# A power and one Newton step for GpSimd's inverse roots, an earlier division, and a later quarter of head scaling

## The chip, the cores and the metric

The kernel runs on one core of a Trainium2 chip. The metric is the device time of one execution in microseconds (us); lower is better. The core's engines work side by side and meet only at semaphores: TensorE (PE: matmuls, and PEld its weight loads), VectorE (DVE), ScalarE (ACT), GpSimd (POOL) and SyncE (SP), which issues most DMAs.

## The reference

The input is eight images x of 32 x 32 x 256 in fp32, that is 8 batches of 1024 tokens with 256 channels. Three residual layers follow each other.

```
x = x + L0_conv_ref(_gn(x), ...)            # group norm; q, k, v; per head layer norm of q and k; linear attention
t = t + L1_attn_ref(_ln_t(t), ...)          # layer norm; softmax attention, 8 heads of 32; output product and bias
t = t + L1_ffn_ref(_ln_t(t), ...)           # layer norm; gates by 8 Sinkhorn rounds; top 512 tokens per expert; 8 expert products
```

Each norm divides by a root: `(v - m) / sqrt(var + eps)`, or `rsqrt(var + eps)` for the heads. There are four kinds per batch: the group norm (one value per channel, a tile of 128x2), the norm of each head of q and k (128x128, done in two halves of 128x64), and the two layer norms over tokens (128x8 each, done in two halves of 128x4). GpSimd computes all these inverse roots. They are what the change rewrites.

## The kernel before

The program is a list of segments. Segment 0 computes only the *front* of batch 0: group norm, linear attention, layer norm and the projections for the softmax attention. Then follow eight segments; in the segment of batch b the softmax attention of batch b runs, and between its instructions lie the *store* steps of batch b-1 (output product "agg", residual, layer norm, gates) and the front steps of batch b+1. The last segments are filled with Sinkhorn rounds, the choice of tokens and the expert products; the tail after the last attention holds the rest of the experts.

The attention of a batch is 64 units (2 groups of heads x 4 blocks of 256 queries x 8 key tiles), taken in 32 pairs; one pair is one *slot* of the plan. Per unit PE makes scores (line 829), ACT takes the exponential into one of four `probs` buffers (L1123), PE multiplies with the values (L851), and DVE adds the probabilities of key tiles 1 to 6 into `prob_sum` (L1489). Four slots are one block. At its end PE turns `prob_sum` into row sums (`total`, L861), ACT copies the accumulator to `acc_sb` (L1113), DVE takes the reciprocal (L1474) and GpSimd multiplies: `divide`, L1156, which writes `attn_T` for agg.

Who waits for whom: an exponential reuses a buffer of `probs` only when DVE has added what was in it; the scores of unit u wait for the exponential of unit u-2; `total` waits for the last addition of its block. So a DVE that is late stops ACT and then PE.

Front and store steps are written down in one list, `order()`, and `spread()` deals them over the slots by their weights in `WORK`; `("rest", n)` leaves n slots empty. Each engine walks the same slots and does its own part of every step, in order, with no reordering afterwards. Steps with work on GpSimd are `gvar` (group norm), `head_stats` (inverse roots of the heads), `head_scale` (multiply q and k by them: quarters 0 to 2 on GpSimd, quarter 3 on DVE; in segment 0 quarters 2 and 3 on DVE), `front_stats` and `store_stats` (`row_deviations`: inverse roots for the layer norms), `resid` (residual plus bias), `pick` and `put` (indirect DMAs of the experts). In the plan of the middle segments slot 1 holds `store_stats` 0, slot 13 `head_stats` 1, slot 14 the last `resid` steps, `sumv`, `qT` and `head_scale` 2 and 3, and slot 17 the rest of `qT` and `dots`, which need all scaled heads.

`rsqrt()` is a first guess by integer arithmetic and three Newton steps of four instructions, 13 instructions. `Chain` puts a semaphore wait behind every one, so each begins only when the one before has ended. It is called 56 times.

Of the kernel before, what the change touches and what calls it, by code (L numbers as in the profile page):

```python
# [29 lines left out]
I32 = mybir.dt.int32  # L30
U32 = mybir.dt.uint32
ALU = mybir.AluOpType
# [3 lines left out]
P = 128  # L36
# [18 lines left out]
BLOCK_PAIRS = BLOCK_UNITS // 2  # L55
# [8 lines left out]
MAX_ROW = 3 * DH  # L64
RSQRT_SEED = 0x5F3759DF
SAFE_SCORE = 64.0
# [18 lines left out]
def order(attend, front, store):  # L85
# [14 lines left out]
             ("head_scale", 1), ("head_stats", 1), ("rest", 1), ("resid", 6), ("resid", 7), ("sumv",), ("qT", 0, 0),  # L100
             ("qT", 1, 0), ("head_scale", 2), ("head_scale", 3), ("rest", 3), ("qT", 0, 1), ("qT", 1, 1), ("dots",),
             ("rest", 1), ("lin", 0), ("lin", 1), ("lin", 2), ("lin", 3), ("front_stats", 0), ("lin", 4),
# [10 lines left out]
    part = {k: "store" for k in store_part} | {k: "attend" for k in attend_part} | {"rest": "rest"}  # L113
# [63 lines left out]
def hybrid_kernel(nc, x, w0, q_gamma, q_beta, k_gamma, k_beta, w1, wagg, bagg, wgate, wexp, out):  # L177
# [7 lines left out]
    with ExitStack() as ctx:  # L185
        def sb(name, shape, dt=F32):
            return ctx.enter_context(nc.sbuf_tensor(name, shape, dt))


        ident = sb("ident", [P, P])  # L190
        ones = sb("ones", [P, P])
        gn_mean = sb("gn_mean", [P, P])
        head_mask = sb("head_mask", [P, P])
        head_ones = sb("head_ones", [P, P], F32R)
        w0_sb = sb("w0_sb", [P, CH, 3 * C])
        w1T = sb("w1T", [P, CH, 3 * C])
        waggT = sb("waggT", [P, CH, C])
        bias = sb("bias", [P, C])
        gate_w = sb("gate_w", [P, CH, E])
        gb = sb("gb", [P, 4])  # L200
        flip = sb("flip", [P, P])
        first_token = sb("first_token", [P, B], I32)
        first_token_f = sb("first_token_f", [P, B])

        x_sb = sb("x_sb", [P, T, C])

        setup_sems = ExitStack()
        with setup_sems:
            build_setup(nc, locals())

        phase = ExitStack()
        with phase:
            build_attention(nc, phase, locals())


def build_setup(nc, env):
# [4 lines left out]
    with ExitStack() as ctx:  # L221
# [33 lines left out]
        def _(pool):  # L255
# [4 lines left out]
            pool.memset(flip[:, :], 0.0).then_inc(filled, 1)  # L260
            pool.wait_ge(filled, 5)
            pool.affine_select(out=ident[:, :], in_=ident[:, :], compare_op=ALU.not_equal, fill=1.0,
# [70 lines left out]

def rsqrt(pool, link, v, y, half):

    link(pool.tensor_scalar(y.bitcast(I32), v.bitcast(I32), -0.5, float(RSQRT_SEED), ALU.mult, ALU.add))
    for _ in range(3):
        link(pool.tensor_tensor(half, y, y, ALU.mult))
        link(pool.tensor_tensor(half, half, v, ALU.mult))
        link(pool.tensor_scalar(half, half, -0.5, 1.5, ALU.mult, ALU.add))  # L340
        link(pool.tensor_tensor(y, y, half, ALU.mult))

# [307 lines left out]
def build_segments(nc, env, segments, routing, first_x_loaded, shifted_by_max):  # L650
# [18 lines left out]
    (gates, col, col_r, row, row_r, slot_token, slot_gate, work, picked, picked_T, best, best_f, best_i, lists,  # L669
     from_first, chosen_f, expert_w, flip, first_token_f, tokens, out_rows) = (env[k] for k in (  # L670
        "gates col col_r row row_r slot_token slot_gate work picked picked_T best best_f best_i lists from_first "
        "chosen_f expert_w flip first_token_f tokens out_rows").split())
    squared_order = [x[1:] for x in order(True, True, True) if x[0] == "square"]
# [72 lines left out]
    with nc.Block() as block:  # L746
# [399 lines left out]
        def _(pool):  # L1146
# [16 lines left out]
            def row_deviations(h, n):  # L1163

                part = slice(T // 2 * h, T // 2 * (h + 1))
                pool.wait_ge(s["moments_ready"], n + 1)
                link(pool.tensor_scalar(ln_v[:, part], mv[:, part, 1], LN_EPS, None, ALU.add))  # L1167
                rsqrt(pool, link, ln_v[:, part], ln_r[:, part], ln_h[:, part])
                negative_product(ln_b[:, part], mv[:, part, 0], ln_r[:, part])
                pool.sem_inc(s["row_r_ready"], 1)  # L1170

            def step(seg, st):
# [6 lines left out]
                elif kind == "gvar":  # L1179
                    await_read(pool, seg, "gvar")  # L1180
                    rsqrt(pool, link, small[:, 4, :], small[:, 5, :], small[:, 6, :])
                    pool.sem_inc(s["channel_r_ready"], 1)
# [11 lines left out]
                elif kind == "head_stats":  # L1194
                    pool.wait_ge(s["head_v_ready"], 2 * seg.fronts + at[0] + 1)
                    part = slice(T // 2 * at[0], T // 2 * (at[0] + 1))
                    rsqrt(pool, link, *(m[:, part, :].rearrange("p t h -> p (t h)") for m in (ss, hr, hh)))
                    pool.sem_inc(s["head_r_ready"], 1)
# [34 lines left out]
            for n, slot in enumerate(plan):  # L1233
                k = slot.pair
                if units and k is None and n and plan[n - 1].pair == pairs - 1:
                    divide(units // T - 1)
                for st in slot.steps:
                    step(*st)
                if k and k > BLOCK_PAIRS and k % BLOCK_PAIRS == 1:
                    divide(k // BLOCK_PAIRS - 1)  # L1240
            for d in range(len(routing.duos) - PICKED, len(routing.duos)) if routing else ():
# [289 lines left out]
```

## Time and profile before

| | us |
|---|---|
| median of 3 runs | 1671.87 (1669.99 to 1672.63) |
| the profiled execution | 1671.7 |
| its span in the profile | 1669.4 |
| mean granted TensorE clock | 0.909 of full speed |

| engine | busy us | share of the span | instructions |
|---|---|---|---|
| PE | 1407.5 | 84% | 10311 |
| DVE | 1061.7 | 64% | 2037 |
| ACT | 870.3 | 52% | 1251 |
| POOL | 583.6 | 35% | 1142 |

Busy shares are means over the whole run. Stretches differ: segment 0 lies at about 22 to 125 us, the first attention segment at 125 to 299 us, six middle segments of about 174 us each from 299 to 1340 us, the last attention segment up to 1480 us, then the tail. In the timeline a row begins with start and length in us, and an entry in square brackets says how long the engine stood idle before it and what released it. In a view by windows PEclk is the granted TensorE clock, 1.00 being 2.4 GHz and 0.50 being 1.2 GHz.

### The profile page before, as it was taken

To read this page: it belongs to the slowest core of one execution; us is meant where nothing else is said; L and a number is where in the kernel's file an instruction comes from. 1 tells how busy PE (TensorE), PEld (TensorE's weight loads), DVE (VectorE), ACT (ScalarE), POOL (GpSimd) and SP (SyncE) were. 2 spreads that over 40 slices of the span, in tenths; PEclk is the share of its full clock that TensorE was granted. 3 is DMA by queue.
4 is the path that set the end of the run, shared out by engine and by line. 5 is a ranking of instruction groups with operands and counts; after the bars stand their busy time and mean duration, and the time that the engine had idled before them with its cause. 6 is when DMAs were issued, how large, how long until landed. Compare 5 with 4: busy or idle time off the path is not lost.

```text
span 1669.4 us, 27948 instructions
## 1 busy us (share of the span) xinstructions
PE 1407.5 (84%) x10311; PEld 931.8 (56%) x10311; DVE 1061.7 (64%) x2037; ACT 870.3 (52%) x1251; POOL 583.6 (35%) x1142
## 2 busy tenths in 40 slices
PE   5678899898989898989898889889888988877763
PEld 3445556566556555565656565556555555555542
DVE  3326776657675857476756766676559698963831
ACT  1336656565656565656565656666554555631110
POOL 1401520453033413441235214520452013364774
PEclk7889999999989998999899999999899996996786
DMA  2033004400350035002600171006200360143452
GB/s 69 26 86 79 1 26 109 119 14 26 83 146 14 27 75 153 14 1 64 178 26 2 30 185 52 1 27 142 94 6 2 70 196 26 45 146 107 146 154 86
DMA packets 66013, 119.05 MB, mean 71 GB/s; under 512 B 10321, under 2 KB 46162, under 8 KB 65874
## 3 DMA queue, kind: packets, MB, share of 16 engines
q1 hardware_dynamic: 56640, 92.04, 20.6%
q0 software_dynamic: 8192, 25.17, 4.9%
q8 instruction: 84, 1.38, 0.3%
q14 instruction: 55, 0.45, 0.1%
q10 hardware_dynamic: 1042, 0.01, 0.0%
HBM read 29.11 MB, written 33.55 MB: 38 GB/s over the span
## 4 chain that ended last, share of the span: by engine, by line
PE 50%; DVE 19%; issue 11%; POOL 10%; ACT 7%; SPq 1%; DMA 1%; ACTq 0%; POOLq 0%; DVEq 0%
PE shared L873 29%; PE acc L851 8%; PE scores L829 8%; DVE prob_sum L1489 7%; ACT probs L1123 3%; PE shared L868 2%; POOL out_dram L1228 2%; PE acc L861 2%; DVE acc_sb L1474 2%; ACT rows L1030 1%; PE acc L848 1%; DVE best_i L1406 1%; DVE bn L1249 1%; DVE work L1408 1%; DVE lin_out L1255 1%
## 5 line engine op out<-in xcount | busy, mean ns | idle before, releaser
L1123 ACT ACTIVATE probs<-scores 128x1024 f32<-128x1024 f32 x512 | 515.8, 1024 | 290.0 <-PE scores L829 146.5
L1489 DVE TENSOR_TENSOR prob_sum<-prob_sum,probs 128x512 f32<-128x512 f32 x640 | 427.2, 726 | 0.0
L829 PE MATMUL scores<-query_stack,key_stack 96*128 96x256 f32 x2048 | 347.5, 309 | 44.6 <-ACT probs L1123 40.8
L829 PEld LDWEIGHTS scores<-query_stack,key_stack 96*128 96x128 f32 x2048 | 281.0, 197 | 124.4 <-ACT probs L1123 76.0
L851 PE MATMUL acc<-probs,v_all 128*32 128x256 f32 x4096 | 302.5, 404 | 0.0
L1156 POOL TENSOR_TENSOR attn_T<-acc_sb 128x256 f32<-128x256 f32 x64 | 57.3, 895 | 429.8 <-DVE acc_sb L1474 417.6
L873 PE MATMUL shared<-w_sb,chan 128*128 128x512 f32 (+1 forms) x512 | 193.0, 515 | 5.0 <-DVE chan L1310 5.0
L851 PEld LDWEIGHTS acc<-probs,v_all 128*32 128x32 f32 x4096 | 118.0, 114 | 118.1 <-issue 48.0
L873 PE MATMUL shared<-chan,w1T 128*128 128x512 f32 x256 | 128.9, 629 | 9.4 <-DVE lo L1359 6.4
L873 PEld LDWEIGHTS shared<-w_sb,chan 128*128 128x128 f32 x512 | 93.5, 196 | 64.7 <-issue 58.2
L1489 DVE TENSOR_TENSOR prob_sum<-probs 128x512 f32<-128x512 f32 x128 | 87.3, 723 | 59.1 <-PE acc L861 45.4
L1474 DVE RECIPROCAL acc_sb<-acc_sb 128x256 f32<-128x256 f32 x64 | 111.6, 1744 | 19.2 <-ACT acc_sb L1113 18.3
L1359 DVE TENSOR_TENSOR lo<-shared,hi 128x512 fp32r<-128x512 f32 x64 | 44.1, 689 | 100.3 <-ACT hi L1076 100.3
L873 PE MATMUL shared<-waggT,attn_T 128*128 128x256 f32 x256 | 81.1, 457 | 28.6 <-DVE resid L1255 17.1
L1167 POOL TENSOR_SCALAR ln_v<-mv 128x4 f32<-128x4 f32 x32 | 13.4, 418 | 260.2 <-DVE mv L1267 258.7
L1325 DVE TENSOR_REDUCE ss<-v_all 128x16 f32<-128x512 f32 x64 | 43.6, 682 | 84.0 <-ACT v_all L1065 83.4
L873 PE MATMUL shared<-lo,hi 128*128 128x256 f32 x256 | 83.7, 486 | 11.9 <-DVE chan L1444 4.0
L1058 ACT ACTIVATE lo<-shared 128x512 f32<-128x512 f32 x64 | 38.2, 597 | 104.9 <-PE shared L873 104.9
L1106 ACT ACTIVATE hi<-shared 128x512 f32<-128x512 f32 x32 | 19.1, 597 | 123.9 <-PE shared L991 123.9
L1076 ACT ACTIVATE hi<-shared 128x512 fp32r<-128x512 f32 x64 | 38.2, 597 | 77.0 <-PE shared L873 77.0
L873 PEld LDWEIGHTS shared<-chan,w1T 128*128 128x128 f32 x256 | 45.8, 197 | 58.2 <-issue 43.1
L873 PEld LDWEIGHTS shared<-waggT,attn_T 128*128 128x128 f32 x256 | 51.7, 220 | 47.5 <-issue 20.9
(168 smaller groups left out, 2047.6 us busy)
## 6 DMA issues: line engine op xcount, KB each, us to landing
query_stack<-hi SPq DMA_DIRECT2D x128, 128.0 KB, 2.5
key_stack<-hi SPq DMA_DIRECT2D x128, 128.0 KB, 2.5
x_sb<-in_x_dram SPq DMA_DIRECT2D x8, 1024.0 KB, 5.9
key_stack<-lo SPq DMA_DIRECT2D x64, 128.0 KB, 2.5
query_stack<-lo SPq DMA_DIRECT2D x64, 128.0 KB, 2.5
out_dram<-resid SPq DMA_DIRECT2D x16, 512.0 KB, 4.2
tokens_scratch<-resid SPq DMA_DIRECT2D x16, 512.0 KB, 5.1
tokens_scratch<-rows SPq DMA_DIRECT2D x16, 512.0 KB, 3.0
```

The source lines that it names most:

```text
L829: last = pe.matmul(score_ps[u % 2][:, QB * r:QB * (r + 1)], key_stack[stack, HG * g + r, P * kt:P * (kt + 1)], query_stack[stack, HG * g + ...
L851: last = pe.matmul(acc[DH * r:DH * (r + 1), 0:QB], v_all[:, g, kt, DH * r:DH * (r + 1)], p[:, QB * r:QB * (r + 1)], start=kt == 0, stop=kt ...
L861: last = pe.matmul(acc_ps[blk % 2][DH * r:DH * (r + 1), QB:2 * QB], ones[:, 0:DH], prob_sum[:, QB * r:QB * (r + 1)], start=False, stop=Tru ...
L873: last = pe.matmul(out, stationary, moving, start=j == 0, stop=j == len(pairs) - 1)
L1058: read(act.activation(qk0[:, at[0], :], ps[:, :], ACT.Copy), seg, *st)
L1076: act.activation(hi[:, j, BANK * h:BANK * (h + 1)].bitcast(F32R), ps[:, :], ACT.Copy) \
L1123: act.activation(probs[:, u % PROBS, :], score_ps[u % 2][:, :], ACT.Exp, scale=DH ** -0.5) \
L1156: pool.tensor_tensor(attn_T[:, g, QB * qb:QB * (qb + 1)], acc_sb[:, 0:QB], acc_sb[:, QB:2 * QB], ALU.mult).then_inc(s["attn_ready"], 1)
L1325: dve.tensor_reduce(ss[:, t, :], squares[:, t % 2, :].rearrange("p (h d) -> p h d", d=DH), AX.X, ALU.add).then_inc(s["squares_summed"], 1)
L1359: read(dve.tensor_tensor(lo[:, j, part].bitcast(F32R), ps[:, :], hi[:, j, part], ALU.subtract), seg, *st)
L1474: dve.reciprocal(acc_sb[:, QB:2 * QB], acc_sb[:, QB:2 * QB]).then_inc(s["recip_ready"], 1)
L1489: dve.tensor_tensor(total[:, part], probs[:, (u - 1) % PROBS, part] if kt == 1 else total[:, part], probs[:, u % PROBS, part], ALU.add).th ...
```

## The change

Three edits.

First, `rsqrt()` takes a power with exponent -0.5 (a two-input instruction of GpSimd; the exponent is read from a new 128x1 tile `minus_half`, repeated along the row) and one Newton step: 5 instructions in place of 13, each still behind a wait.

Second, where GpSimd divides a finished block, in the slot after the block's end, it now does so before the slot's steps instead of behind them.

Third, in `order()` the three empty slots that followed `head_scale` 3 are split, 1.5 ahead of it and 1.5 behind. In the plan of the middle segments `head_scale` 3 moves from slot 14 to slot 16, in the first attention segment from 12 to 14; `qT` 0,0 moves from the first to the second half of its slot. The steps behind keep their slots. Segment 0 has no empty slots and keeps its order.

```diff
-RSQRT_SEED = 0x5F3759DF
...
-             ("qT", 1, 0), ("head_scale", 2), ("head_scale", 3), ("rest", 3), ("qT", 0, 1), ("qT", 1, 1), ("dots",),
+             ("qT", 1, 0), ("head_scale", 2), ("rest", 1.5), ("head_scale", 3), ("rest", 1.5), ("qT", 0, 1), ("qT", 1, 1), ("dots",),
...
+            pool.memset(env["minus_half"][:, :], -0.5).then_inc(filled, 1)
...
-    link(pool.tensor_scalar(y.bitcast(I32), v.bitcast(I32), -0.5, float(RSQRT_SEED), ALU.mult, ALU.add))
-    for _ in range(3):
-        link(pool.tensor_tensor(half, y, y, ALU.mult))
-        link(pool.tensor_tensor(half, half, v, ALU.mult))
-        link(pool.tensor_scalar(half, half, -0.5, 1.5, ALU.mult, ALU.add))
-        link(pool.tensor_tensor(y, y, half, ALU.mult))
+    link(pool.tensor_tensor(y, v, minus_half[:, 0:1].to_broadcast(list(v.shape)), ALU.pow))
+    link(pool.tensor_tensor(half, y, y, ALU.mult))
+    link(pool.tensor_tensor(half, half, v, ALU.mult))
+    link(pool.tensor_scalar(half, half, -0.5, 1.5, ALU.mult, ALU.add))
+    link(pool.tensor_tensor(y, y, half, ALU.mult))
...
+                if k and k > BLOCK_PAIRS and k % BLOCK_PAIRS == 1:
+                    divide(k // BLOCK_PAIRS - 1)
                 for st in slot.steps:
                     step(*st)
-                if k and k > BLOCK_PAIRS and k % BLOCK_PAIRS == 1:
-                    divide(k // BLOCK_PAIRS - 1)
```

On DVE, in a middle segment around slots 13 to 17, the rows before are these (L743 is head scaling, L1337 the sum of values, L1474 the reciprocal, "prob_sum<-probs" the first addition of a block):

```order
L1331 TENSOR_SCALAR ss<-ss 128x64
L1489 TENSOR_TENSOR prob_sum<-prob_sum,probs 128x512 x4
L1337 TENSOR_SCALAR hi<-shared,gb 128x256
L1489 TENSOR_TENSOR prob_sum<-prob_sum,probs 128x512 x4
L743 TENSOR_TENSOR lo<-lo,hr 128x512 x2
L1489 TENSOR_TENSOR prob_sum<-prob_sum,probs 128x512 x2
L1489 TENSOR_TENSOR prob_sum<-probs 128x512 x2
L1474 RECIPROCAL acc_sb<-acc_sb 128x256
```

The same place in the changed kernel:

```order
L1331 TENSOR_SCALAR ss<-ss 128x64
L1489 TENSOR_TENSOR prob_sum<-prob_sum,probs 128x512 x4
L1337 TENSOR_SCALAR hi<-shared,gb 128x256
L1489 TENSOR_TENSOR prob_sum<-prob_sum,probs 128x512 x6
L743 TENSOR_TENSOR lo<-lo,hr 128x512 x2
L1489 TENSOR_TENSOR prob_sum<-probs 128x512 x2
L1474 RECIPROCAL acc_sb<-acc_sb 128x256
```

The two scaling instructions stood ahead of the block's last two additions and now stand behind them, ahead of the next block's first.

On GpSimd, the end of a middle segment's slot 1 before (L1156 is the division of the last block; the rows of the second and third Newton step stand above):

```order
L341 TENSOR_TENSOR ln_r<-ln_r,ln_h 128x4
L1160 TENSOR_TENSOR ln_b<-mv,ln_r 128x4
L1161 TENSOR_SCALAR ln_b<-ln_b 128x4
L1156 TENSOR_TENSOR attn_T<-acc_sb 128x256
L336 TENSOR_SCALAR small<-small 128x2
```

The same slot in the changed kernel (L337 is the power; the "x3" are the divisions of three blocks, the last of which is the one above):

```order
L1156 TENSOR_TENSOR attn_T<-acc_sb 128x256 x3
L1167 TENSOR_SCALAR ln_v<-mv 128x4
L337 TENSOR_TENSOR ln_r<-ln_v,minus_half 128x4
L338 TENSOR_TENSOR ln_h<-ln_r 128x4
L339 TENSOR_TENSOR ln_h<-ln_h,ln_v 128x4
L340 TENSOR_SCALAR ln_h<-ln_h 128x4
L341 TENSOR_TENSOR ln_r<-ln_r,ln_h 128x4
L1160 TENSOR_TENSOR ln_b<-mv,ln_r 128x4
L1161 TENSOR_SCALAR ln_b<-ln_b 128x4
L337 TENSOR_TENSOR small<-small,minus_half 128x2
```

The division left its place behind the inverse roots of `store_stats` 0 and stands ahead of them. In slot 13 it moves the same way past `head_stats` 1.

## Rows read from the trace of the kernel before

**Rows 1.** The page, the chain that ended last by engine.

```profile
PE 50%; DVE 19%; issue 11%; POOL 10%; ACT 7%; SPq 1%; DMA 1%; ACTq 0%; POOLq 0%; DVEq 0%
```

**Rows 2.** Waits, whole run: us in total, times, longest.

```profile
ACT rows L1030 <- POOLq L1170: 38.3, 10, 15.1
...
PEld acc L861 <- DVE prob_sum L1489: 34.0, 12, 4.2
...
PE shared L873 <- POOL attn_T L1156: 11.3, 6, 2.4
```

**Rows 3.** Timeline of a middle segment, slots 13 to 16.

```profile
715.92 0.61 POOL L336 TENSOR_SCALAR hr<-ss 128x64 int32<-128x64 int32 x1 [4.24 <-DVE ss L1331]
...
723.39 1.82 DVE L743 TENSOR_TENSOR lo<-lo,hr 128x512 f32<-128x512 f32 x2 [1.76 <-POOLq L1198]
...
725.13 2.34 DVE L1489 TENSOR_TENSOR prob_sum<-prob_sum,probs 128x512 f32<-128x512 f32 x2
...
727.53 0.88 PE L861 MATMUL acc<-prob_sum,ones 128*32 128x256 f32 x8 [3.98 <-DVE prob_sum L1489]
```

**Rows 4.** Chain of waits, 715.5 to 723.4 us, by line.

```profile
by line: issue 33.2%; POOL hh L339 20.9%; POOL hh L338 19.6%; POOL hh L340 17.7%; POOL hr L341 16.5%; POOL hr L336 7.8%; DVE ss L1331 1.8%; DVE lo L743 0.5%; POOLq L1198 0.3%
```

**Rows 5.** Windows: window, length, PE, PEld, DVE, ACT, POOL busy, PEclk, DMA, GB/s.

```profile
723.40:727.50 4.10, 0.15 (x2) 0.00 (x0) 4.07 (x4) 0.00 (x0) 4.02 (x4) 1.00 0.01 2
727.50:732.00 4.50, 4.47 (x36) 2.95 (x37) 3.48 (x3) 3.13 (x4) 1.89 (x2) 0.62 0.01 2
...
820.00:822.00 2.00, 1.48 (x4) 0.66 (x2) 0.69 (x3) 0.41 (x1) 1.42 (x8) 0.50 0.90 205
...
828.00:830.00 2.00, 2.00 (x18) 0.77 (x10) 2.00 (x5) 0.00 (x0) 0.00 (x0) 0.50 0.35 123
```

**Rows 6.** Timeline of a middle segment, slots 1 and 2.

```profile
819.66 1.82 PE L873 MATMUL shared<-waggT,attn_T 128*128 128x256 f32 x4 [2.22 <-DVE resid L1255]
...
822.33 0.72 POOL L1156 TENSOR_TENSOR attn_T<-acc_sb 128x256 f32<-128x256 f32 x1 [0.18 <-POOL ln_b L1161]
...
823.20 2.05 PE L873 MATMUL shared<-waggT,attn_T 128*128 128x256 f32 x4 [1.72 <-POOL attn_T L1156]
```

**Rows 7.** Timeline of segment 0, POOL's inverse roots and who waits.

```profile
25.08 0.19 POOL L338 TENSOR_TENSOR small<-small 128x2 f32<-128x2 f32 x1
...
26.18 0.19 POOL L338 TENSOR_TENSOR small<-small 128x2 f32<-128x2 f32 x1
...
55.08 0.24 POOL L336 TENSOR_SCALAR hr<-ss 128x64 int32<-128x64 int32 x1 [1.68 <-DVE ss L1331]
55.41 0.29 POOL L338 TENSOR_TENSOR hh<-hr 128x64 f32<-128x64 f32 x1
...
56.91 0.29 POOL L338 TENSOR_TENSOR hh<-hr 128x64 f32<-128x64 f32 x1
...
59.91 2.49 DVE L743 TENSOR_TENSOR lo<-lo,hr 128x512 f32<-128x512 f32 x4 [4.52 <-POOLq L1198]
...
80.44 2.07 ACT L1030 ACTIVATE rows<-lin_out,ln_b,ln_r 128x256 f32<-128x256 f32 x4 [15.13 <-POOLq L1170]
```

**Rows 8.** Lines, whole run: DVE's reciprocal and one addition.

```profile
L1474 DVE RECIPROCAL acc_sb<-acc_sb 128x256 f32<-128x256 f32 x64 | 111.6, 1744 | 19.2 <-ACT acc_sb L1113 18.3
...
L1255 DVE TENSOR_TENSOR resid<-shared,resid 128x256 f32<-128x256 f32 x64 | 26.8, 420 | 49.9 <-PE shared L873 49.1
```

**Rows 9.** Timeline: a GpSimd instruction beside four additions of DVE.

```profile
839.49 2.79 POOL L338 TENSOR_TENSOR ln_h<-ln_r 128x4 f32<-128x4 f32 x1
839.73 2.49 DVE L1489 TENSOR_TENSOR prob_sum<-prob_sum,probs 128x512 f32<-128x512 f32 x4
```

**Rows 10.** Timeline of the first attention segment, slot 12.

```profile
191.24 1.83 DVE L743 TENSOR_TENSOR lo<-lo,hr 128x512 f32<-128x512 f32 x2 [1.76 <-POOLq L1198]
```

**Rows 11.** Timeline of the tail, ScalarE behind `store_stats` 0 and 1.

```profile
1492.50 1.09 ACT L1030 ACTIVATE rows<-resid,ln_b,ln_r 128x256 f32<-128x256 f32 x2 [5.98 <-POOLq L1170]
...
1500.29 0.60 ACT L1030 ACTIVATE rows<-resid,ln_b,ln_r 128x256 f32<-128x256 f32 x1 [2.97 <-POOLq L1170]
```

More of the change, by code:

```diff
@@ L203, in hybrid_kernel @@
         first_token_f = sb("first_token_f", [P, B])
+        minus_half = sb("minus_half", [P, 1])
         x_sb = sb("x_sb", [P, T, C])
@@ L260, in _ @@
             pool.memset(flip[:, :], 0.0).then_inc(filled, 1)
-            pool.wait_ge(filled, 5)
+            pool.memset(env["minus_half"][:, :], -0.5).then_inc(filled, 1)
+            pool.wait_ge(filled, 6)
             pool.affine_select(out=ident[:, :], in_=ident[:, :], compare_op=ALU.not_equal, fill=1.0,
@@ L331, in __call__, with rsqrt @@
         self.engine.wait_ge(self.done, self.count)
-def rsqrt(pool, link, v, y, half):
-    link(pool.tensor_scalar(y.bitcast(I32), v.bitcast(I32), -0.5, float(RSQRT_SEED), ALU.mult, ALU.add))
-    for _ in range(3):
-        link(pool.tensor_tensor(half, y, y, ALU.mult))
-        link(pool.tensor_tensor(half, half, v, ALU.mult))
-        link(pool.tensor_scalar(half, half, -0.5, 1.5, ALU.mult, ALU.add))
-        link(pool.tensor_tensor(y, y, half, ALU.mult))
+def rsqrt(pool, link, minus_half, v, y, half):
+    link(pool.tensor_tensor(y, v, minus_half[:, 0:1].to_broadcast(list(v.shape)), ALU.pow))
[3 more added lines that the diff above has]
+    link(pool.tensor_tensor(y, y, half, ALU.mult))
 def build_attention(nc, ctx, env):
@@ L669, in build_segments @@
     (gates, col, col_r, row, row_r, slot_token, slot_gate, work, picked, picked_T, best, best_f, best_i, lists,
-     from_first, chosen_f, expert_w, flip, first_token_f, tokens, out_rows) = (env[k] for k in (
+     from_first, chosen_f, expert_w, flip, first_token_f, tokens, out_rows, minus_half) = (env[k] for k in (
         "gates col col_r row row_r slot_token slot_gate work picked picked_T best best_f best_i lists from_first "
-        "chosen_f expert_w flip first_token_f tokens out_rows").split())
+        "chosen_f expert_w flip first_token_f tokens out_rows minus_half").split())
     squared_order = [x[1:] for x in order(True, True, True) if x[0] == "square"]
@@ L1167, in row_deviations @@
                 link(pool.tensor_scalar(ln_v[:, part], mv[:, part, 1], LN_EPS, None, ALU.add))
-                rsqrt(pool, link, ln_v[:, part], ln_r[:, part], ln_h[:, part])
+                rsqrt(pool, link, minus_half, ln_v[:, part], ln_r[:, part], ln_h[:, part])
                 negative_product(ln_b[:, part], mv[:, part, 0], ln_r[:, part])
@@ L1180, in step @@
                     await_read(pool, seg, "gvar")
-                    rsqrt(pool, link, small[:, 4, :], small[:, 5, :], small[:, 6, :])
+                    rsqrt(pool, link, minus_half, small[:, 4, :], small[:, 5, :], small[:, 6, :])
                     pool.sem_inc(s["channel_r_ready"], 1)
@@ L1196, in step @@
                     part = slice(T // 2 * at[0], T // 2 * (at[0] + 1))
-                    rsqrt(pool, link, *(m[:, part, :].rearrange("p t h -> p (t h)") for m in (ss, hr, hh)))
+                    rsqrt(pool, link, minus_half, *(m[:, part, :].rearrange("p t h -> p (t h)") for m in (ss, hr, hh)))
                     pool.sem_inc(s["head_r_ready"], 1)
```

## The prediction, made before the changed kernel ran

> **What bounds the kernel now.** I read the page's busy shares first: PE is busy 84% of the span, GpSimd only 35%, so a change on GpSimd seems to touch nothing. The chain of work that ended last says otherwise: 10% of it, some 167 us, lies on GpSimd [rows 1]. The list of waits shows where. Four kinds of wait belong to this change: ScalarE's layer norm behind the inverse roots, PE's row sums (L861) behind DVE's last additions, PE's output product behind the division [rows 2], and DVE's head scaling behind `head_stats` [rows 3]. Then the timelines of those places.
>
> The place that comes six times, once per middle segment, is the end of slot 15. DVE stands idle for 1.76 us until `head_stats` 1 ends on GpSimd, scales its quarter in 1.82 us, and only then makes the block's last two additions, in 2.34 us; PE meanwhile waits 3.98 us at L861 [rows 3]. The chain of waits through 715.5 to 723.4 us is almost nothing but the thirteen dependent instructions of `rsqrt` and the gaps between them, counted as "issue" [rows 4]. In this window PE works 0.15 of 4.10 us, and in the 4.5 us behind it the granted clock is 0.62, though PE is busy for 4.47 us [rows 5]. So the stall is paid twice, as idle time and as a slow restart.
>
> The second place is slot 2: PE has waited 2.22 us for DVE and then 1.72 us more for `attn_T`, which GpSimd wrote at 822.33 us because `store_stats` 0 stood ahead of it [rows 6].
>
> **The change part by part.** All savings are set against the profiled execution, 1671.7 us (span 1669.4 and 2.3 around it), which agrees with the median 1671.87.
>
> *What the Newton steps free.* Undisturbed, one step of four instructions takes 1.50 us on 128x64 (55.41 to 56.91) and 1.10 us on 128x2 (25.08 to 26.18); I use 1.10 for 128x4 too [rows 7]. Two steps go: 3.0 and 2.2 us per call. The integer guess goes too, 0.33 us with its gap (55.08 to 55.41).
>
> *What the power costs.* No row shows one. Lower end: an ordinary two-input instruction, 0.29 us at 128x64 (L338). Per element GpSimd needs (0.72 - 0.29) / 192 = 2.2 ns [rows 6, 7]. The nearest row for a function that is more than one pass is DVE's reciprocal, 1744 ns against 420 ns for a two-input instruction of the same size, a factor of 4.2 [rows 8]. A power is at least two such functions and a product, so I take a factor of ten: 20 ns per element over a base of 0.2, that is 1.5 us at 128x64 and 0.3 us at 128x4 and 128x2. Upper end: 9 us at 128x64, twice the 4.8 us of the whole chain that it replaces (55.08 to 59.91). I choose 1.5 because only that value follows from a row for a function; both ends stay for the range.
>
> *Segment 0.* Nothing covers GpSimd here, and three calls are on the path: `gvar`; `head_stats` 1, for which DVE waits 4.52 us; and `front_stats` 0, behind 15.13 us of waiting on ScalarE [rows 7]. `head_stats` 0 ends long before it is needed, `front_stats` 1 lies under the first projections. Gain: 2.2 + (3.0 + 0.3 - 1.5) + 2.1 = 6.1 us.
>
> *Slots 13 to 17, six middle segments.* In the new order the last two additions follow the others directly. DVE was free at 721.63 (723.39 less its wait), so they end at about 724.0 even at the contended 2.34 us, and PE, which was ready at 723.55 (727.53 less 3.98), waits some 0.45. PE regains 3.5 us. Without the idle stretch I expect the clock to stay up, which gives back 4.5 x 0.38 = 1.7 us [rows 3, 5]. What is late next: scaling starts at 724.0 and ends by 725.8 if GpSimd has the roots; it began them at 715.92 and took 7.4 us until DVE went on at 723.39, 0.57 per instruction. Now it begins at about 717, behind the division that is ahead, and needs 1.5 for the power and 4 x 0.57 = 2.3 for the Newton step, so 720.8. That leaves 3.2 us of cover for the power. Queued behind the scaling are the next block's first additions and the reciprocal; they are late by 1.8 us, but the exponentials that need them feed scores behind `qT` and `dots` of slot 17, so PE does not see it. `qT` 0,1 itself wants the scaled heads at about 726.4, just after 725.8. Gain 3.5 + 1.7 = 5.2 us, six times: 31.2 us.
>
> *Slot 2, six middle segments.* The division now runs when the reciprocal is ready, some 6 us earlier, so PE's wait for `attn_T` goes: 11.3 us in six waits [rows 2]. The division's own 0.7 us delays `store_stats` 0, which is shortened by more. The 2.22 us wait for DVE ahead of it stays, and I assume that the clock still falls there.
>
> *First attention segment.* DVE's 1.76 us wait goes, but here the scaling stays inside a block of empty slots and goes on standing ahead of six of its additions [rows 10]. I count 1.5 us.
>
> *Tail.* Both `store_stats` of the last batch are waited for, 5.98 and 2.97 us on ScalarE [rows 11], and gates and Sinkhorn rounds follow. Two calls, 2.1 each: 4.2 us.
>
> *At nothing:* the memset of one column in the setup, `qT` 0,0 half a slot later (ScalarE and PE have other work there), and the calls whose readers are slots away. The DMAs of SP keep their order; GpSimd's picks and puts move only around a division of 0.7 us.
>
> Sum: 6.1 + 31.2 + 11.3 + 1.5 + 4.2 = 54.3 us. 1671.7 - 54.3 = 1617.4 us.
>
> One rule speaks against the change. A GpSimd instruction on a 128x4 tile took 2.79 us when four additions of DVE ran beside it, where 0.2 is usual: the two engines exclude each other [rows 9]. The Trainium skill ("SBUF — State Buffer", section "SBUF: two separate sides") says that the port they share is locked for a whole instruction, against DVE instructions with two SBUF inputs too. The trace agrees for GpSimd as the one that waits; a long GpSimd instruction that holds DVE is not in it.
>
> **The rivals.**
>
> *The power is long.* Before, DVE's additions slipped between thirteen short instructions. One power of P us would hold them for P, and the roots come late as well. At slot 13 DVE has its additions back to back with nothing to spare, so every us of P beyond 1.5 is lost at L861: the 5.2 us gained there, and the 1.9 us at slot 2, are used up at P = 1.5 + 5.2 = 6.7 even without harm at `head_stats` 0, with it at about 6. At the upper end of 9 us the block's six additions start at 726 and end at 730.6, so L861 is 3.1 us later than before; with some 5 us at `head_stats` 0 that is 8 us in each of seven attention segments, 56 us, and 8 us in segment 0, less 11 us from slot 2: about 1725 us. For it: the lock of rows 9, and that no row bounds P from above. Against it: the reciprocal's factor is only 4.2.
>
> *The stall moves on.* DVE works as much as before, and GpSimd beside it can stretch an addition from 0.62 us [rows 9] to 1.17 [rows 3]. If L861 still waits long enough for the clock to fall, a middle segment gains DVE's 1.76 us and little more, 2.4 instead of 5.2, and half of slot 2's gain is given back to DVE's wait: 54.3 - 17 - 5.6 = 32, so 1640 us. For it: DVE's additions are late at L861 twelve times in the run [rows 2], and only six of these are this place. Against it: at slot 16 PE has work ready that needs no addition.
>
> *The clock holds at slots 2 and 3 too.* The five windows of 2 us from 820 to 830 us, of which the first and the last are shown, hold 8 us of PE's work at a clock of 0.50 [rows 5]; if the shorter gap keeps the clock up, 4 us more come back in each of six segments: 1594 us. Against it: the clock falls right behind the 2.22 us wait [rows 6], which the change does not touch.
>
> *The change changes nothing* (the waits are replaced by others at once, as a busy share of 84% suggests): within 0.2% of 1671.7, which is about what a measurement can tell from no change.
>
> **How the numbers follow.** Forecast 0.56, stall moves on 0.19, clock holds 0.12, long power 0.10, nothing 0.03. The predicted time is the forecast's, 1617.4. The range takes in the clock's case and the moved stall with some room for a power of 3 to 4 us, and leaves out the long power: 1594 to 1650 us. Faster 0.87, same 0.03, slower 0.10.
>
> **What would show it.** In the new profile L337's mean at 128x64 near 1.5 us; no wait of DVE L743 for POOLq in the middle segments; L861's wait there under 1 us and a granted clock of 1.00 right behind it; no wait of PE L873 for `attn_T`; DVE's wait for the heads in segment 0 near 2.7 us; GpSimd's share of the chain down to about 4%; middle segments of about 167 us instead of 174. Wrong would be: L337 above 4 us, additions that grow longer beside it, or L861's wait found again one block later.

## The result and the profile after

The changed kernel takes 1698.3 us (median of 9 runs, 1697.9 to 1714.5) against 1669.0 of the kernel before in the same comparison (10 runs). The ratio is 1.019 [1.016, 1.021]: 29 us slower where 54 us faster was forecast, and outside the range. The profiled execution has a span of 1697.3 us, 27.9 more than before, so it can be used for the account.

First the price of the power. The trace's rows for line 337, by shape; the columns are count, then ns minimum/median/maximum:

```profile
L337 POOL TENSOR_TENSOR ln_r<-ln_v,minus_half x32: 1036/1317/1567, 85.0 to 1525.9; 128x4 f32<-128x4 f32 x32
L337 POOL TENSOR_TENSOR hr<-ss,minus_half x16: 10518/10550/10973, 41.9 to 1266.5; 128x64 f32<-128x64 f32 x16
L337 POOL TENSOR_TENSOR small<-small,minus_half x8: 725/726/1102, 24.6 to 1204.3; 128x2 f32<-128x2 f32 x8
```

At 128x64 it is 10.55 us, not 1.5: seven times the assumed price, and above the upper end of 9. From 2 to 64 columns it grows by (10550 - 726) / 62 = 158 ns per column. At 128x4 and 128x2 (1.3 and 0.73 us) it is dearer than the 0.3 assumed, but less than the guess and two steps that it replaces (2.5 us).

The chain of work that ended last, by engine, answers to [rows 1]; GpSimd's share went from 10% to 22%, not down to 4%:

```profile
PE 42%; POOL 22%; DVE 19%; issue 8%; ACT 6%; DMA 1%; SPq 1%; POOLq 0%; ACTq 0%; DVEq 0%
```

The waits after, for [rows 2] (us in total, times, longest):

```profile
DVE lo L743 <- POOLq L1198: 70.8, 8, 17.3
PE shared L868 <- POOL lo L743: 69.3, 15, 9.1
...
ACT rows L1030 <- POOLq L1170: 22.0, 10, 12.2
...
PE acc L861 <- DVE prob_sum L1489: 3.3, 5, 0.9
```

As forecast, L861 hardly waits any more, the wait for `attn_T` is gone (it has no row), and ScalarE's was nearly halved. In their place stand two others, 140 us together, where the kernel before had 16.9 us of VectorE's wait for the roots and no wait of PE for GpSimd's scaling. The timeline of the middle segment that [rows 3] shows, in the new program:

```profile
733.08 0.63 PE L868 MATMUL shared<-ident,lo 128*128 128x128 f32 x4 [1.56 <-POOL lo L743]
...
734.03 10.97 POOL L337 TENSOR_TENSOR hr<-ss,minus_half 128x64 f32<-128x64 f32 x1
...
734.93 3.68 DVE L1489 TENSOR_TENSOR prob_sum<-prob_sum,probs 128x512 f32<-128x512 f32 x6
...
735.06 1.12 PE L868 MATMUL shared<-ident,lo 128*128 128x128 f32 x4 [1.35 <-DVE hi L1337]
...
742.19 0.64 PE L861 MATMUL acc<-prob_sum,ones 128*32 128x256 f32 x8
...
746.59 1.82 DVE L743 TENSOR_TENSOR lo<-lo,hr 128x512 f32<-128x512 f32 x2 [7.97 <-POOLq L1198]
746.68 2.31 POOL L1192 TENSOR_TENSOR resid<-lin_out,bias 128x256 f32<-128x256 f32 x2 [0.18 <-POOL hr L341]
...
748.95 2.95 POOL L743 TENSOR_TENSOR lo<-lo,hr 128x512 f32<-128x512 f32 x2
...
751.11 1.02 ACT L1123 ACTIVATE probs<-scores 128x1024 f32<-128x1024 f32 x1 [6.88 <-DVE prob_sum L1489]
752.00 1.94 PE L868 MATMUL shared<-ident,lo 128*128 128x128 f32 x8 [7.16 <-POOL lo L743]
```

The reader is to see three things. DVE's six additions beside the power take 3.68 us, 0.61 each: the power does not hold them. In the whole run 56 additions begin and end inside one of the sixteen powers of 128x64, and none of them takes longer than 0.69 us. Next, the roots end 12.5 us after their start, at 746.5; DVE waits 7.97 us for them, GpSimd's own quarter (L743) comes behind two residual additions, and PE waits 7.16 us for that quarter. Last, PE waits already at 733.08 us, for a quarter that stands behind the power of `head_stats` 0; in the four windows of 2 us from 734 to 742 us the granted clock is 0.72, 0.50, 0.50 and 0.57. The windows behind the second power, with PE's busy time as the second number and the granted clock as the third from the end:

```profile
746.00:750.00 4.00, 0.00 (x0) 0.00 (x0) 3.42 (x4) 0.00 (x0) 3.74 (x5) 0.82 0.00 0
750.00:754.00 4.00, 2.00 (x12) 1.70 (x16) 4.00 (x4) 1.82 (x3) 2.95 (x3) 0.50 0.01 2
```

Slot 2 went the other way. For [rows 5, 6]:

```profile
838.16 0.73 POOL L1156 TENSOR_TENSOR attn_T<-acc_sb 128x256 f32<-128x256 f32 x1 [17.84 <-DVE acc_sb L1474]
...
842.14 1.99 PE L873 MATMUL shared<-waggT,attn_T 128*128 128x256 f32 x8 [2.22 <-DVE resid L1255]
```

```profile
842.00:844.00 2.00, 1.86 (x8) 1.44 (x8) 1.38 (x5) 1.77 (x3) 0.73 (x4) 1.00 0.86 199
844.00:846.00 2.00, 1.54 (x11) 1.05 (x14) 1.62 (x10) 0.21 (x1) 0.00 (x0) 1.00 0.92 254
```

PE still waits 2.22 us for DVE, but the 1.72 for `attn_T` behind it is gone, and the clock stays at 1.00, the upper of its two levels (2.4 GHz), where it had stood at 0.50 for some 10 us. Segment 0 and the tail, for [rows 7, 11]:

```profile
58.10 10.52 POOL L337 TENSOR_TENSOR hr<-ss,minus_half 128x64 f32<-128x64 f32 x1
...
70.21 2.50 DVE L743 TENSOR_TENSOR lo<-lo,hr 128x512 f32<-128x512 f32 x4 [17.34 <-POOLq L1198]
...
1522.37 1.09 ACT L1030 ACTIVATE rows<-resid,ln_b,ln_r 128x256 f32<-128x256 f32 x2 [4.65 <-POOLq L1170]
...
1528.83 0.60 ACT L1030 ACTIVATE rows<-resid,ln_b,ln_r 128x256 f32<-128x256 f32 x1 [2.01 <-POOLq L1170]
```

To book the difference I cut each trace at two marks on DVE, which each front has once: the write of `small` by L1317 (about slot 8) and L1345 (slot 17). In the middle segment of [rows 3] the first is at 691.23 before, and after it is this row:

```profile
704.25 0.16 DVE L1317 SCALAR_TENSOR_TENSOR small<-small 128x2 f32<-128x2 f32 x1
```

The table gives us against the kernel before in the profiled executions (in the last line the before kernel has 408.5 us from its last mark to its end). The last three columns are experiments told below. Two cautions: the last line holds the last attention segment besides the tail, and it came out 1.8 us shorter in a program whose marks all stood as before (the one with the spare powers); and the profiled execution of the last column was the longest of its four, 5.8 us above their median.

| stretch | forecast | after | small powers, 3 steps | small powers, 2 steps | the same, quarter back |
|---|---|---|---|---|---|
| start to the first attention segment's slot 8 | -6.1 | +5.2 | -7.0 | -8.0 | -8.2 |
| its slots 8 to 17 | -1.5 | +6.1 | -0.7 | -1.3 | -0.9 |
| slots 8 to 17, six later segments | -31.2 | +52.9 | +3.2 | -17.8 | -1.0 |
| slot 17 to slot 8 of the next, six | -11.3 | -32.2 | -24.6 | -22.5 | -14.2 |
| the end | -4.2 | -4.1 | -7.4 | -7.7 | -5.9 |
| sum | -54.3 | +27.9 | -36.5 | -57.3 | -30.2 |

The two powers of a middle segment both cost. From the segment's first mark to L861 at the end of slot 15 the changed kernel takes 37.94 us and the kernel with small powers and three steps 32.75, so `head_stats` 0 has cost 5.2 us by then (the waits of 1.56 and 1.35 us and the low clock behind them). `head_stats` 1 adds 3.5 us before slot 17, which is the growth of PE's wait there from 3.7 to 7.2. Together they are the 8.7 us between 47.1 and 55.8 in the table of roots below.

### The profile page after: what moved, and what is told of

Read it like the earlier page. It is cut to its first block, busy times and chain, and to the rows that moved or that the text cites. A ratio compares the mean times of both kernels' runs of the same rounds, so it can differ in the third digit from the quotient of the medians.

```text
span 1697.3 us, 27501 instructions
## 1 busy us (share of the span) xinstructions
PE 1399.2 (82%) x10311; PEld 928.8 (55%) x10311; DVE 1079.5 (64%) x2037; ACT 872.9 (51%) x1251; POOL 623.0 (37%) x695
## 4 chain that ended last, share of the span: by engine, by line
PE 42%; POOL 22%; DVE 19%; issue 8%; ACT 6%; DMA 1%; SPq 1%; POOLq 0%; ACTq 0%; DVEq 0%
PE shared L873 23%; POOL hr L337 10%; DVE prob_sum L1489 8%; PE scores L829 7%; PE acc L851 7%; POOL lo L743 3%; PE shared L868 3%; POOL resid L1192 2%; ACT probs L1123 2%; POOL out_dram L1228 2%; DVE acc_sb L1474 2%; PE acc L861 1%; PE acc L848 1%; DVE bn L1249 1%; ACT rows L1030 1%
## 5 line engine op out<-in xcount | busy, mean ns | idle before, releaser
L829 PE MATMUL scores<-query_stack,key_stack 96*128 96x256 f32 x2048 | 351.9, 314 | 36.4 <-ACT probs L1123 33.4
L829 PEld LDWEIGHTS scores<-query_stack,key_stack 96*128 96x128 f32 x2048 | 288.4, 203 | 115.7 <-ACT probs L1123 62.4
L1156 POOL TENSOR_TENSOR attn_T<-acc_sb 128x256 f32<-128x256 f32 x64 | 54.0, 844 | 597.7 <-DVE acc_sb L1474 587.6
L337 POOL TENSOR_TENSOR hr<-ss,minus_half 128x64 f32<-128x64 f32 x16 | 171.7, 10730 | 97.8 <-DVE ss L1331 97.8
L873 PE MATMUL shared<-w_sb,chan 128*128 128x512 f32 (+1 forms) x512 | 186.2, 500 | 3.3 <-DVE chan L1310 3.3
L1489 DVE TENSOR_TENSOR prob_sum<-probs 128x512 f32<-128x512 f32 x128 | 98.7, 812 | 50.0 <-PE acc L861 49.9
L873 PEld LDWEIGHTS shared<-w_sb,chan 128*128 128x128 f32 x512 | 91.1, 191 | 60.6 <-issue 54.3
L1474 DVE RECIPROCAL acc_sb<-acc_sb 128x256 f32<-128x256 f32 x64 | 111.5, 1742 | 16.6 <-ACT acc_sb L1113 15.8
L868 PE MATMUL shared<-ident,lo 128*128 128x128 f32 x128 | 28.7, 384 | 90.0 <-POOL lo L743 69.3
L873 PE MATMUL shared<-waggT,attn_T 128*128 128x256 f32 x256 | 65.2, 391 | 15.5 <-DVE resid L1255 15.3
L873 PEld LDWEIGHTS shared<-chan,w1T 128*128 128x128 f32 x256 | 45.2, 195 | 56.9 <-issue 42.8
```

Source lines behind the costliest of these rows:

```text
L337: link(pool.tensor_tensor(y, v, minus_half[:, 0:1].to_broadcast(list(v.shape)), ALU.pow))
L829: last = pe.matmul(score_ps[u % 2][:, QB * r:QB * (r + 1)], key_stack[stack, HG * g + r, P * kt:P * (kt + 1)], query_stack[stack, HG * g + ...
L868: last = pe.transpose(ps[:, P * j:P * (j + 1)], m, ident[:, :])
L873: last = pe.matmul(out, stationary, moving, start=j == 0, stop=j == len(pairs) - 1)
L1156: pool.tensor_tensor(attn_T[:, g, QB * qb:QB * (qb + 1)], acc_sb[:, 0:QB], acc_sb[:, QB:2 * QB], ALU.mult).then_inc(s["attn_ready"], 1)
L1474: dve.reciprocal(acc_sb[:, QB:2 * QB], acc_sb[:, QB:2 * QB]).then_inc(s["recip_ready"], 1)
```

## The experiments

Every kernel was timed beside the kernel before on the same chip; ratios have 95% intervals. The theory after the comparison: the 128x64 power is long, it costs whoever stands behind it in GpSimd's queue, and the two orders by themselves are a gain. The rival: the power also holds VectorE, or the orders are a loss too.

**Each part alone.**

The power alone is the kernel before with the `rsqrt` of the changed kernel; both orders are those of before. The division alone:

```diff
+                if k and k > BLOCK_PAIRS and k % BLOCK_PAIRS == 1:
+                    divide(k // BLOCK_PAIRS - 1)
                 for st in slot.steps:
                     step(*st)
-                if k and k > BLOCK_PAIRS and k % BLOCK_PAIRS == 1:
-                    divide(k // BLOCK_PAIRS - 1)
```

The quarter alone:

```diff
-             ("qT", 1, 0), ("head_scale", 2), ("head_scale", 3), ("rest", 3), ...
+             ("qT", 1, 0), ("head_scale", 2), ("rest", 1.5), ("head_scale", 3), ("rest", 1.5), ...
```

> The kernel before with the power and one Newton step in every inverse root, no reordering. Queue theory (the power of 10.5 us at 128x64 is late only for those who stand behind it on GpSimd or wait for its roots): slower than the changed kernel too, because DVE's scaling still stands ahead of the block's last two additions; each attention segment loses the changed kernel's 9.0 us at slots 13 to 17 and some 3 us more, and slot 2 gives back about 2 us for the shorter store_stats: about 1750 us (1720 to 1770), with L861's wait in slot 16 above 10 us. Lock theory (the power holds DVE's two-input additions for its whole length): additions of 5 to 10 us beside L337. If the power is not the cause of the loss: 1640 us or less.

Measured: 1721.6 us, ratio 1.031 [1.029, 1.033]. The power alone costs 52 us. PE's wait in the place of [rows 3] is then

```profile
760.84 1.08 PE L861 MATMUL acc<-prob_sum,ones 128*32 128x256 f32 x8 [9.29 <-DVE prob_sum L1489]
```

This is the lower edge of what the queue theory expected, with a wait just under its 10 us. The lock theory's additions of 5 to 10 us are not there: the longest of the 640 second and later additions of the run took 1.67 us.

> The kernel before with the division first in its slot, nothing else. If the 5.7 us that a middle segment of the changed kernel gained outside slots 13 to 17 come from the earlier division (no gap between output products, so the clock stays up): 6 x 5.7 = 34 us faster, 1636 us, and a granted clock of 1.00 in slots 2 and 3. If only the wait for attn_T goes and the clock still falls: 11 us faster, 1658 us. If the shorter store_stats was what counted: within 5 us of before.

Measured: 1646.2 us, 0.988 [0.985, 0.991], 23 us faster. No wait for `attn_T` is left, and at slot 2 the clock still falls, but for some 4 us and not 10:

```profile
808.00:810.00 2.00, 2.00 (x6) 1.41 (x5) 1.12 (x5) 0.00 (x1) 1.42 (x8) 0.50 0.93 211
810.00:812.00 2.00, 1.70 (x8) 1.29 (x6) 1.30 (x7) 1.09 (x2) 0.04 (x1) 0.69 0.92 337
812.00:814.00 2.00, 2.00 (x25) 1.24 (x24) 1.72 (x4) 0.00 (x0) 0.00 (x0) 1.00 1.02 342
```

That lies between the two cases expected: 11 us of waiting and about as much of clock. The profile also shows a price. From slot 17 to the next slot 8 the six segments gain 27.0 us, but in slots 8 to 17 they lose 8.7: in slot 13 the division now stands ahead of `head_stats` 1, which begins 1.2 us later behind the first mark, and PE's wait at L861 grows from 3.98 to 4.62 us.

> The kernel before with the last quarter of head scaling 1.5 slots later, nothing else. My term of 5.2 us for each of six middle segments holds: L861's wait in slot 16 under 1 us, 31 us faster, 1639 us. Rival (the stall only moves on, to the next block's additions or to qT): 10 to 15 us faster at most, 1657 us. Second rival (a late scaling costs): slower than 1669.

Measured: 1663.4 us, 0.996 [0.994, 0.998], 6 us instead of 31. The ten runs lie between 1658.1 and 1670.1 us, and the profiled one is near the top (1669.3); in it the middle segments' slots 8 to 17 gain nothing at all (282.3 us, before 282.2). So the trace says why 31 us did not come, and not where the 6 of the median come from. It shows a middle segment, slots 15 to 17:

```profile
719.26 0.64 PE L861 MATMUL acc<-prob_sum,ones 128*32 128x256 f32 x8
...
721.02 2.30 POOL L1192 TENSOR_TENSOR resid<-lin_out,bias 128x256 f32<-128x256 f32 x2
...
723.29 2.50 POOL L743 TENSOR_TENSOR lo<-lo,hr 128x512 f32<-128x512 f32 x2
...
725.88 1.45 PE L868 MATMUL shared<-ident,lo 128*128 128x128 f32 x8 [3.98 <-POOL lo L743]
```

L861 waits no more, and 24 further matmuls later PE waits the same 3.98 us for GpSimd's quarter of the same heads; the window behind it (725.90 to 729.90) has a clock of 0.57. The stall had two enders, one behind the other on two engines, and I had followed only VectorE's.

**The power at the small shapes only.**

`newton_rsqrt` is the old function, guess and three steps:

```diff
-                    rsqrt(pool, link, minus_half, *(... for m in (ss, hr, hh)))
+                    newton_rsqrt(pool, link, *(... for m in (ss, hr, hh)))
```

> The changed kernel, but the two calls per batch on 128x64 (head_stats) use the integer guess and three Newton steps again; the power stays where it works on 128x4 and 128x2, with both new orders. Queue theory: the whole loss of the changed kernel hangs on these two calls, and the gains that I forecast come out, with the clock's case at slot 2 on top: 1669 - 31 (slots 13 to 17) - 34 (slot 2) - 4 (segment 0) - 4 (tail) = about 1596 us (1585 to 1615). If the new orders are a loss in themselves: above 1660 us.

Measured: 1634.1 us, 0.979 [0.977, 0.980]. Taking the power off the 128x64 tiles alone turns +29 us into -35: this one size is the whole loss and more. It is not the 1596 expected either (1585 to 1615), since PE still waits 3.67 us for GpSimd's quarter in slot 17.

**Does a long power hold anyone who doesn't wait for it?** One more power per attention segment, unread, where GpSimd is idle:

```diff
+                if k is not None and k % PAIRS == 26:
+                    spare, source = (m[:, 0:T // 2, :].rearrange("p t h -> p (t h)") for m in (hh, hr))
+                    link(pool.tensor_tensor(spare, source, minus_half[:, 0:1].to_broadcast([P, T // 2 * 2 * H]), ALU.pow))
```

> The kernel before with one more power of 128x64 on GpSimd in slot 26 of each of the eight attention segments, whose result nothing reads. Theory (the power costs only what stands behind it in GpSimd's queue): GpSimd was idle there, the power takes about 10.5 us and the time is that of before, 1669.6 +- 4 us. Rival (the power holds VectorE off the memory it shares with GpSimd): the six additions of a slot beside it wait for its end, up to 10.5 us in each of 8 segments, 1690 to 1750 us; stretched additions (1.1 us in place of 0.6) alone would give 1685 to 1695.

Measured: 1675.6 us, 1.0048 [1.0028, 1.0068]. The profiled execution has a span of 1667.6 us (before 1669.4), and all sixteen marks stand within 0.15 us of before. In slot 26:

```profile
768.60 10.55 POOL L1245 TENSOR_TENSOR hh<-hr,minus_half 128x64 f32<-128x64 f32 x1
...
768.94 2.48 DVE L1494 TENSOR_TENSOR prob_sum<-prob_sum,probs 128x512 f32<-128x512 f32 x4
...
776.01 2.49 DVE L1494 TENSOR_TENSOR prob_sum<-prob_sum,probs 128x512 f32<-128x512 f32 x4
```

Without the power the same eight additions take 2.49 and 2.49 us in the kernel before. So eight powers of 10.55 us, 84 us of GpSimd, move nothing in this execution, and a lock that holds VectorE for the length of the power is refuted. The medians lie 8 us apart all the same, and this one is 2 us above the range expected. The profiled execution was the shortest of the five, so it can't explain this; even that is 1 us per power.

**Both orders with the old roots, and a shorter root.**

The first kernel has both edits of order and the old `rsqrt` everywhere. The second is the kernel with small powers, with one step fewer at 128x64:

```diff
-    for _ in range(3):
+    for _ in range(2):
```

> The kernel before with both changes of order (division first in its slot, last quarter of the head scaling 1.5 slots later) and the old roots everywhere. The division alone gave -23.4 us, the quarter alone -6.2. If they touch different waits the sum is 1640 us (1637 to 1643). If both remove the same clock drop or the same wait, it is 1646 or 1647, no better than the division alone. If the quarter's new place costs once the division is early, over 1648. The difference to 1634.1, the same with powers of 128x4 and 128x2, is then what the small powers are worth (6 us in the first case).

Measured: 1647.5 us, 0.987 [0.985, 0.990], the same as the division alone. The later quarter adds nothing here, as in the second case expected, but not because both edits remove the same wait: the roots end late, and PE waits 3.66 us for GpSimd's quarter in this kernel too. Against it, the powers at 128x4 and 128x2 are worth 1647.5 - 1634.1 = 13 us.

> The changed kernel with the 128x64 roots by the old guess and two Newton steps, not three; powers for 128x4 and 128x2 stay. A step is four instructions, 0.61 + 0.65 + 0.24 + 0.64 us and gaps, 2.4 to 2.8 us. Theory (GpSimd's quarter ends last in slot 17): TensorE's 3.67 us wait for it shrinks to about 1 us in six middle segments, 1634.1 - 6 x 2.6 = 1618 us (1613 to 1626). Rival (the wait is replaced at once by VectorE's or ScalarE's work of the same slot): 1630 to 1635 us.

Measured: 1613.4 us, 0.967 [0.964, 0.969]; repeated on another chip (below), 1613.4 and 0.967. That is the lower edge of what the theory expected. The root in slot 13 ends 1.9 us sooner, and the kernel takes 21 us less, as much as slots 8 to 17 of the six later segments lose in the table. Slots 15 to 17:

```profile
697.37 0.64 PE L872 MATMUL acc<-prob_sum,ones 128*32 128x256 f32 x8
...
698.59 2.95 POOL L754 TENSOR_TENSOR lo<-lo,hr 128x512 f32<-128x512 f32 x2
...
701.64 1.06 PE L879 MATMUL shared<-ident,lo 128*128 128x128 f32 x8 [1.62 <-issue]
```

```profile
700.90:704.90 4.00, 3.02 (x32) 2.23 (x33) 4.00 (x4) 2.70 (x4) 1.69 (x2) 1.00 0.01 2
```

(L872, L754 and L879 are L861, L743 and L868.) What is left is 1.62 us, and the clock stays at 1.00. In a middle segment, from the first instruction of `head_stats` 1 to the end of the last, and PE's wait in slot 17:

| kernel | root, us | PE waits, us | slots 8 to 17, us |
|---|---|---|---|
| small powers, two steps | 5.8 | 1.6 | 43.8 |
| small powers, three steps | 7.7 | 3.7 | 47.1 |
| both orders, old roots | 7.7 | 3.7 | 48.1 |
| later quarter alone | 8.0 | 4.0 | 47.0 |
| after | 12.5 | 7.2 | 55.8 |

It is the segment of [rows 3]; from segment to segment the last column varies by up to 1.5 us in the second and third kernel. With a root of 5.8 us VectorE does not wait (it begins its quarter 0.5 us behind the root's end), and PE waits all the same: for GpSimd's quarter, which the prediction did not follow.

**Is the quarter's wait a matter of what stands ahead of it?** GpSimd does its quarter 2 before residual additions 6 and 7; the other engines' orders stay.

```diff
+                    if st in (("resid", 6), ("resid", 7)) and seg.has("front"):
+                        held.append((seg, st))
+                        continue
                     step(seg, st)
+                    if st == ("head_scale", 2):
+                        for late in held: step(*late)
```

> The kernel with the last quarter of the head scaling later (1663.4 us), in which GpSimd does its own quarter 2 ahead of the residual additions 6 and 7 and not behind them; the other engines' orders are the same. Theory (GpSimd's own quarter is what is late next, and that is why the later last quarter gave 6 and not 31 us): its quarter ends about 2.3 us earlier, TensorE's wait of 4.0 us for it in slot 17 falls to under 2 us in each of six middle segments, 1663.4 - 6 x 2.3 = 1650 us (1646 to 1656). Rival (the wait is VectorE's or the clock's matter, GpSimd's quarter only ends last by chance): 1660 to 1667 us.

Measured: 1658.9 us, 0.994 [0.992, 0.996]. PE's wait falls from 3.98 to 2.16 us and slots 8 to 17 from 47.0 to 45.2, nearly as expected, but the stretch behind grows from 127.1 to 128.9: the clock stands at 0.50 until some 5 us later at slots 2 and 3, and dips once more in between. Why it does is not settled. The median lies between the two ranges expected, and the intervals of this kernel and the one without the swap overlap.

> The kernel of 1613.4 us (both orders, powers for 128x4 and 128x2, old guess and two Newton steps for 128x64) with GpSimd's own head-scale quarter ahead of residual additions 6 and 7. In the kernel with the later quarter alone this order shortened slots 8 to 17 of a middle segment by 1.9 us and lengthened the rest by 1.8. Theory (each step that brings GpSimd's quarter forward is worth its length only until ScalarE's and VectorE's work of slot 17 ends last, and that point is now reached): 1610 to 1616 us. Rival (the queue in front of the quarter still sets the end): 1613.4 - 6 x 2 = 1601 us.

Measured: 1622.6 us, 0.974 [0.970, 0.978], 9 us slower than without the swap. Both numbers expected are missed. The quarter is early now, and the next wait is ScalarE's:

```profile
701.26 1.06 PE L879 MATMUL shared<-ident,lo 128*128 128x128 f32 x8
...
705.25 5.47 PE L884 MATMUL shared<-rows,lo 128*128 128x128 f32 x32 [1.92 <-ACT hi L1082]
```

Without the swap the same 32 matmuls took 3.84 us, behind a wait of 0.24. L884 begins 39.3 us behind the first mark with the swap and without it. So the theory's point is reached: what ends last is ScalarE's copy (L1082), behind an exponential that waits for VectorE's first additions of the block. Bringing the quarter forward only turned 1.62 + 0.24 us of waiting into one of 1.92, behind which the clock falls. That is what slots 8 to 17 show (43.8 us without the swap, 45.4 with it); the rest of the 9 us is not followed here.

**Is the later quarter worth anything once the root is short?**

In the kernel of 1613.4 us the quarter goes back to its old place:

```diff
-             ("qT", 1, 0), ("head_scale", 2), ("rest", 1.5), ("head_scale", 3), ("rest", 1.5), ...
+             ("qT", 1, 0), ("head_scale", 2), ("head_scale", 3), ("rest", 3), ...
```

> The kernel of 1613.4 us with the last quarter of the head scaling back in its old place: the division first, powers for 128x4 and 128x2, and the old guess with two Newton steps for 128x64. Theory A (the later quarter pays once GpSimd's own quarter is early, since VectorE's additions then come before it): with the quarter back the wait of the ones products for prob_sum returns, about 4 us in each of six middle segments and with it the low clock of slot 17: 1613.4 + 6 x 4 = 1637 us (1628 to 1645). Theory B (the quarter's place is worth nothing, as 1647.5 against 1646.2 says of the kernels with old roots): 1610 to 1618 us.

Measured: 1635.8 us, 0.981 [0.979, 0.983], 22 us slower than with the quarter later (expected 23.6). The old wait is back with its clock:

```profile
706.89 0.64 PE L872 MATMUL acc<-prob_sum,ones 128*32 128x256 f32 x8 [3.12 <-DVE prob_sum L1500]
```

```profile
707.00:711.00 4.00, 4.00 (x34) 2.85 (x34) 2.88 (x3) 3.37 (x4) 0.75 (x1) 0.60 0.01 2
```

By the medians the same edit is worth 6 us with old roots, 0 with old roots and the early division, and 22 with short roots.

> The same kernel as the one of 1613.4 us (both orders, powers for 128x4 and 128x2, guess and two Newton steps for 128x64), timed beside the one with the quarter in its old place: 1611 to 1616 us. If the clock's dips fall elsewhere from program to program by chance alone, a second profile of the same program should show them in other slots; if they follow the waits, in the same slots (slots 2 and 3, and none in slot 17).

Measured: 1613.4 us, 0.967 [0.966, 0.969]. In the middle segment cut at the marks, the windows with a granted clock under 0.98 lie 124 to 130 us and 146 to 150 us behind the first mark in both profiles, and none in slot 17. In these two profiles the dips lie where the program puts them, and not by chance.

## Why the prediction was wrong, point by point

- **The step that failed is the price of the power**: 1.5 us chosen at 128x64, 10.55 measured. The 9 us of the long-power rival was the nearer number, and it had the chance 0.10. The factor of ten came from another engine's reciprocal; no row showed any function on GpSimd, and between ends of 0.29 and 9 us that analogy could not carry 0.56. That the removed chain was 4.8 us long, so that P above 4.8 makes every call longer, should have weighed more. (Twice 4.8 is 9.6 and not 9, which is still under the power measured.)
- **Segment 0**, -6.1 forecast, +5.2 measured for the stretch: two powers in a row, DVE waits 17.34 us.
- **Slots 13 to 17**, -31.2 forecast, +52.9 measured. Two steps are wrong. The price is the larger. The other would have failed at the right price too: "what is late next" followed VectorE's scaling and left out GpSimd's own quarter, which stands behind two residual additions (in the kernel before, behind the division too) and there ended at 729.38 us, just behind L861's stall. A third term was put at nothing among "the calls whose readers are slots away": `head_stats` 0, which costs 5.2 us per middle segment with the long power. With the old roots and the later quarter alone, 6 us came and not 31, none of it in this stretch of its profile. L861's wait did go, and the clock did hold where no wait took its place (small powers, two steps).
- **Slot 2**, -11.3 forecast for the stretch behind slot 17, which shrank by 27.0 us with the division alone and by 32.2 in the changed kernel. Not forecast was what the division costs in slot 13, 8.7 us in six segments with the old roots. The wait for `attn_T` was sized right. The clock was assumed to fall behind the 2.22 us wait alone; it does not in the changed kernel, and falls for some 4 us instead of 10 with the division alone. The rival *The clock holds at slots 2 and 3 too* described this stretch: its 11.3 and 24 us make 35.
- **Tail**, -4.2 forecast, -4.1 measured, by luck. The two waits shrank by 1.3 and 1.0 us and not by 2.1 each, because a power of 128x4 took 1.3 us and not 0.3. The stretch holds the last attention segment too, and it became 6.2 us shorter with the division alone.
- **The power is long**, the rival that came true in its direction, has a wrong half. Its amounts were good: 56 us for the seven attention segments, where slots 8 to 17 lost 59.0, with 5 of 8 us per segment at `head_stats` 0, where it was 5.2. Its 1725 us was too long mainly because slot 2 gave back 32 us and not 11. Its reason, the lock, is not there: additions beside a power took 0.61 us each, and L861 does not wait. What costs is the lateness in GpSimd's queue. The rule that I cited from the Trainium skill ("SBUF — State Buffer", section "SBUF: two separate sides"), a lock for a whole instruction, is not what this power shows beside VectorE's two-input additions; here the measurement decides.
- *The stall moves on* was right in kind: with the later quarter alone the wait came back behind the block's edge. It named the wrong engine: its reason was stretched additions, the cause is GpSimd's quarter.
- The forecast's total is nearly that of the kernel with small powers and two steps, -57.3 us in its profile, but by other terms: -17.8 in place of -31.2, and -22.5 in place of -11.3. That agreement is luck.

The version that beats both: both orders, powers at 128x4 and 128x2, the old guess with two Newton steps at 128x64: 1613.4 us, 3.3% below before. Its 128x64 roots have one step fewer than before, so they are less exact; what a third step costs there is 21 us.

## What to carry to other kernels

Where an instruction is new to the trace and its price decides the sign, a value borrowed from another engine is no basis for a chance above a half: give the upper end its own forecast. When a stall is taken away, list every operand that the next consumer needs and follow each one on its own engine, the queue ahead of it included; the one left out ends last. And an edit's worth depends on the others: the same later quarter gave 6, 0 and 22 us.

## What the runs showed of the hardware

- A GpSimd power takes 0.73, 1.3 and 10.55 us on 2, 4 and 64 columns of 128 partitions, about 158 ns per column; an ordinary two-input instruction on 64 columns took 0.29.
- A 10.55 us power runs beside VectorE's two-input additions without stretching them (0.62 us each in rows of four, with and without). GpSimd's ordinary two-input instructions do stretch them: beside L1192 and L743 (1.2 to 1.5 us each) the two additions at 748.33 us in the changed kernel took 2.66 us. Why the one does and the other doesn't, no run shows.
- The granted clock kept 1.00 over a gap of PE of 2.22 us at slot 2 of the changed kernel and over 1.62 in slot 17 of the fastest. It fell behind gaps of 1.92 (the swapped kernel), 3.1, 4.0 and 7.2 us, behind 1.56 and 1.35 us in slot 13 of the changed kernel, and behind the same 2.2 us at slot 2 with the division alone and in the fastest kernel. So the gap's length alone doesn't say it; the runs don't settle what does.
